# Perceiver layer with expert units: the row store behind unit 2's loads, additions by half unit, blocks closed without GpSimd's drain, evictions ahead of weight splits

### Which function is being tuned?

```python
x = x + xattn(ctx_1024, layernorm(x), ...)    # 32 x 1601 context rows, windows of 16, softmax pooling
x = x + attn(layernorm(x), ...)               # 16 heads, k^T v products, layer norm, output projection
x = x + ffn(layernorm(x), ...)

# ffn: N = 2048 rows, E = 8 experts, TOP_K = 4, I = 512, D = 256
logits = x @ router_weight.T + router_bias
topk_logits, topk_idx = top_k(logits, 4)
combine = zeros((N, E)).at[arange(N)[:, None], topk_idx].set(softmax(topk_logits))
gate, up = split(einsum('nd,ejd->nej', x, gate_up_proj) + gate_up_proj_bias, 2)
gate = minimum(gate, 7.0); up = clip(up, -7.0, 7.0)
act = (up + 1.0) * gate * sigmoid(1.702 * gate)
out = einsum('nei,edi->ned', act, down_proj) + down_proj_bias
y = einsum('ned,ne->nd', out, combine)
```

### What was edited?

The store of `rows` to `out` moves from between unit 1's and unit 2's loads to behind unit 2's rows and the first half of its gate and up weights. The additions of a unit wait for its two halves one after the other, not for both at once. All three blocks close with `no_gpsimd_drain=True`; GpSimd now waits for its last memset in `clear`. In ScalarE's step 0 of a unit, the second eviction of two units earlier comes ahead of the split of the down weights.

```diff
-        block = ctx.enter_context(nc.Block())
+        block = ctx.enter_context(nc.Block(no_gpsimd_drain=True))
@@ clear
         pool.memset(lent, 0.0).then_inc(self.filled, 1)
+        pool.wait_ge(self.filled, 2)
@@ experts, sync
                 if there(u + 1):
                     load_bias(u + 1, 1 - p, expert)
                     weights.load_down(sp, u + 1, expert)
-                if isinstance(u, int) and u == 0:
-                    sp.wait_ge(biased, NTILE // 2)
-                    sp.dma_start(out.rearrange("(t b) s d -> (b s) t d", b=2), rows[:, :, :]).then_inc(out_stored, 16)
                 if there(u + 2):
                     load_x(u + 2, p, first_row)
                     for half in range(2):
                         weights.load_gate_up(sp, u + 2, half, expert)
+                        if u == 0 and half == 0:
+                            sp.wait_ge(biased, NTILE // 2)
+                            sp.dma_start(out.rearrange("(t b) s d -> (b s) t d", b=2), rows[:, :, :])\
+                              .then_inc(out_stored, 16)
@@ experts, gpsimd
             def add(u):
-                pool.wait_ge(s["y"], 2 * (u + 1))
                 if u:
                     pool.wait_ge(added, additions(u))
                 for j in range(TILES[u]):
+                    if j % (TILES[u] // 2) == 0:
+                        pool.wait_ge(s["y"], 2 * u + 1 + j // (TILES[u] // 2))
                     pool.indirect_dma_start(flat, bass.IndirectOffsetOnAxis(ap=token[u % 4][:, j:j + 1], axis=0),
@@ experts, scalar
                     if it == 0:
                         need(act, "down", u, back=2, per=2)
-                        weights.down_high(act, u, p)
                         if there(u - 2):
                             evict(u - 2, p, 1)
+                        weights.down_high(act, u, p)
```

### What does the profiler show before the change?

The page is one execution under the profiler, slowest core; times in us unless marked ns, Lnnn a source line. Parts: engine busy times, 40 slices in busy tenths (PEclk is TensorE's granted clock), DMA queues, the critical chain, the costliest instruction groups (busy, mean ns, idle before and its releaser), DMA issues. The chain is left out here.

```text
span 1280.4 us, 24412 instructions
## 1 busy us (share of the span) xinstructions
PE 1185.0 (93%) x7917; PEld 1067.1 (83%) x7917; DVE 918.9 (72%) x1652; ACT 833.4 (65%) x1465; POOL 383.6 (30%) x413
## 2 busy tenths in 40 slices
PE   7999999999999999999888999937799999999993
PEld 6989999999999999998667777735689889888983
DVE  2477778777777777776647777763688888888882
ACT  2377877878777887877645445513477777767672
POOL 2000000000000000000022455453066686676675
PEclk9999999999999999999989999957899999999997
DMA  4598999999989966565110111122465576576543
GB/s 169 178 270 245 247 248 244 252 239 252 249 243 246 244 207 188 180 196 150 49 50 5 47 50 49 42 89 72 157 158 158 135 171 169 148 173 160 152 114 35
DMA packets 103989, 205.77 MB, mean 161 GB/s; under 512 B 18665, under 2 KB 45553, under 8 KB 103922
## 3 DMA queue, kind: packets, MB, share of 16 engines
q1 hardware_dynamic: 81010, 166.78, 43.2%
q0 software_dynamic: 22912, 38.17, 15.1%
HBM read 164.93 MB, written 42.12 MB: 162 GB/s over the span
## 5 line engine op out<-in xcount | busy, mean ns | idle before, releaser
L493 DVE TENSOR_TENSOR n_lo<-n_raw,n_hi 112x1024 fp32r<-112x1024 f32 x128 | 156.2, 1220 | 14.9 <-ACT n_hi L368 14.7
L631 PE MATMUL ps_m<-v_hi,w_hi 128*128 128x256 f32 x512 | 150.4, 294 | 4.6 <-DVE w_lo L498 4.6
L498 DVE TENSOR_TENSOR w_lo<-ps_v,w_hi 128x512 fp32r<-128x512 f32 x128 | 87.7, 685 | 89.3 <-ACT w_hi L380 89.3
L1475 POOL DMA_DIRECT2D r_xs<-a_bias_row x40 | 24.5, 612 | 411.1 <-PE ps_s L598 411.1
L631 PE MATMUL ps_m<-v_lo,w_hi 128*128 128x256 f32 x512 | 145.1, 283 | 0.0
L631 PE MATMUL ps_m<-v_hi,w_lo 128*128 128x256 f32 x512 | 145.1, 283 | 0.0
L598 PE MATMUL ps_s<-halves,g_hi 128*128 128x404 f32 x512 | 141.5, 357 | 0.2 <-DVE halves L488 0.2
L1814 POOL DMA_INDIRECT out<-e_y,e_token x64 | 116.9, 1827 | 80.0 <-ACT e_y L1867 60.4
L368 ACT ACTIVATE n_hi<-n_raw 112x1024 fp32r<-112x1024 f32 x128 | 135.1, 1055 | 1.1 <-DMA n_raw<-ctxN 1.1
L1888 ACT ACTIVATE stage<-e_ps_u,e_gub 128x512 f32<-128x512 f32 (+1 forms) x96 | 59.3, 618 | 113.9 <-PE e_ps_u L2029 71.0
L488 DVE TENSOR_TENSOR halves<-stage,halves 128x1616 fp32r<-128x1616 f32 x64 | 117.8, 1840 | 14.7 <-ACT halves L361 14.7
(11 more groups left out here) (282 smaller groups left out, 3383.1 us busy)
## 6 DMA issues: line engine op xcount, KB each, us to landing
stage<-ctxT SPq DMA_DIRECT2D x64, 808.0 KB, 7.0
n_raw<-ctxN SPq DMA_DIRECT2D x64, 448.0 KB, 5.9
n_raw<-ctxN SPq DMA_DIRECT2D x64, 384.0 KB, 7.1
e_gu_raw<-gu SPq DMA_DIRECT2D x48, 512.0 KB
r_xs<-a_bias_row POOLq DMA_DIRECT2D x40, 514.0 KB, 4.7
e_dn_raw<-dn SPq DMA_DIRECT2D x24, 512.0 KB, 3.6
e_x_raw<-r_xs SPq DMA_DIRECT2D x16, 514.0 KB, 5.0
rows<-ws_w SPq DMA_DIRECT2D x4, 1024.0 KB, 7.0
```

What stands on the lines that cost most here:

```text
L493: dve.tensor_tensor(n_lo[b][:, :, :], n_raw[c % 2][:, :, b, :], n_hi[b][:, :, :].bitcast(F32), ALU.subtract).then_inc(n_lo_done, 1)
L498: dve.tensor_tensor(w_lo[c % 2][:, :, :, b, :].rearrange("p h k q -> p k h q"), ps_v[b][:, :].rearrange("p (k h q) -> p k h q", k=CT, h=2) ...
L631: mm = pe.matmul(ps_m[:, 0:D], x[:, h, k, :, :], y[:, ft, :], start=c == 0 and h == 0 and k == 0 and i == 0, stop=c == CH - 1 and h == 1 a ...
```

### What were the times without the change?

| what | value |
|---|---|
| median of 3 runs | 1282.7 us (1277.51 to 1285.39) |
| profiled execution, its own time | 1282.15 us, mean granted clock 0.969 |
| its span | 1280.4 us |
| TensorE busy | 1185.0 us (93%) |
| VectorE, ScalarE busy | 918.9 us (72%), 833.4 us (65%) |
| GpSimd busy | 383.6 us (30%) |
| longest wait of TensorE for a unit's rows (`e_ps_x` for `e_x_raw`) | 8.1 us |
| GpSimd's additions (`out`) waiting for ScalarE's evictions (`e_y`) | 60.4 us in 8 waits |

### What happened to the run time?

Change in run time: -1.3%.

| | before | after |
|---|---|---|
| median | 1283.89 us (1277.51 to 1285.39) | 1266.47 us (1264.73 to 1268.01) |
| ratio | | 0.9873, 95% interval 0.9836 to 0.9911 |
| profiled execution, its own time | 1282.15 us | 1268.01 us |
| its span | 1280.4 us | 1266.3 us |

To see where, both spans are cut at the same five events: the start of GpSimd's last scatter, the first turning of rows on TensorE (`e_ps_x`), the first gate group of unit 1, the first gate group of unit 2, and the second down product of unit 21. Starts of matmul groups are those of the chain of waits, where a group that overlaps the one before it begins some 0.16 us later than in the timeline.

The account below looks back on a forecast made before the run. The prediction took TensorE to bound the expert stage, so gains come only at its ends and the block boundary before it: 3.5 + 9 + 4.7 + 1 = 18 us, giving 1265 us, 8 times in 10 between 1258 and 1274.

Parts of the forecast that it names:

- boundary: Block change before the expert stage: without the drain, the first row load waits only for the scatter's landing; 3.5 to 4 us saved.
- steady units: Middle of the expert stage: matmuls run nearly back to back, so moved evictions and earlier additions should be hidden there.
- start: First units of the expert stage: unit 2's rows, issued ahead of the store, land before they are needed; about 10 us.
- tail: Last units: unit 21's additions, half issued early with the split behind, land some 5 us sooner; 4.7 us saved.
- the deduction of 1: Beginning of the experts: some of the 10 us may return as a wait for unit 3's rows; 9 counted.
- The second part of the 10 us: Two groups behind TensorE's wait for unit 2's rows: 2.56 and 2.15 us where later ones need 1.39.
- the last closing: End of the last block: its closing may give 1 us more.
- the 1.04 us of the split: End of the stage: unit 21's additions start only after its second half is evicted, behind a 1.04 us split.
- unit 22's evictions: End of the stage: these take over once unit 21 lands some 5 us sooner, leaving 4.7 us saved.
- The other side: Expert stage: evictions first delay the down-split, VectorE stalls, 24 units lose 1.2 us each; 1294 us; slower had 0.03.

### Why was the prediction right?

It had said 1265 us, between 1258 and 1274, faster by more than 1 per cent with 0.76; the median is 1266.47, down from 1283.89. The main cause: in the kernel before, the rows of unit 2 were loaded behind the store of the residual rows (2 MB) on the same queue, and TensorE stood still for 8.1 us in unit 1 and then took 2.56 and 2.15 us for two matmul groups that take 1.4 otherwise. Moving the store alone took unit 1 from 28.28 to 17.56 us, the largest piece of the gain; moving nothing but that one row load ahead of the store gave 17.81. The store held the load up in two ways: SyncE stood at it from 890.47 to 901.40 us until VectorE had put the bias on the rows, and the load, issued at 902.60, then took 8.59 us instead of 3.45. No run parts the two. An estimate from these times: TensorE wanted the rows at 903.13 us; issued at 902.60 and 3.45 us under way they would still have come 2.9 us late, while issued 18.0 us after the first turning, as in the changed kernel, they would have been in time even with 8.59 us. The missing drains gave about 2.6 us at the boundary and 2.6 at the end, the additions by halves 3.7 us between the last units' matmuls and the last addition.

That the sum came out so near is in part luck: by the traces boundary, start and tail gave 20.8 us where 18.2 were forecast, and the steady units and the first 27 us of the expert stage took back 2.1 that the forecast did not have.

Point by point:

- **TensorE bounds the steady units, so what moves there is hidden.** Nearly. Three units took 45.34 us before and 45.59 after, and from unit 2 to the second down product of unit 21 the kernel lost 1.7 us. The forecast had nothing for this. What lengthened is VectorE's clip of the up values (128x512), from 431 to 494 ns in the mean, on the chain that feeds TensorE once in three units. In the changed kernel 14 of 54 clips fall 0.56 to 0.63 us behind the issue of an addition by GpSimd and take 0.69 to 0.73 us; before, none did. It isn't the late weight split: with the split back in front it stayed at 45.59 us. It isn't the waits by halves alone either: with whole units it was 45.73. Nor is it the store (alone: 45.39) or the drains (put back: 45.56). Each of the two remaining edits shifts the additions against the clips, and either shift is enough: with the split back in front 14 clips were slow, with whole units 21, with the store moved alone none. That reading rests on the coincidence in the traces; no run moved the additions away by itself.
- **Boundary: 3.5 to 4 us, because the first row load must still wait for the scatter to land.** The mechanism was right, the size in part by luck. The load was issued 3.1 us sooner after the last scatter's start (5.13 instead of 8.22), and the first turning of rows on TensorE (`e_ps_x`), which needs that load, came 3.95 us sooner. The landing was put at 3.7 us by the additions and took 5.1; the remaining difference came from the load itself, 3.3 us instead of 4.2. That was not the drain's doing: with the drains put back the load was issued after 7.75 us and took 3.3 as well. So the drain was worth 2.6 us here.
- **Start: 10 us, of which 9 remain, because unit 3's rows may wait behind the store.** The mechanism held, the deduction of 1 did not: unit 1 shortened by 10.7 us. The forecast put the lateness down to the load's place behind the store and did not name the 10.9 us that SyncE waited there before it could issue anything. Unit 3's rows were issued at 911.22 us, 9 us ahead of TensorE's need at 920.17, and no wait for them shows. The second part of the 10 us, the slow groups, is in the granted clock. These are the stretches 907 to 911 and 911 to 915 us in the kernel before (bounds: length, then busy us and count for PE, PEld, DVE, ACT and POOL, granted clock, DMA share, GB/s):

```profile
907.00:911.00 4.00, 0.00 (x0) 0.00 (x0) 0.00 (x0) 0.00 (x0) 0.00 (x0) 0.50 0.91 266
911.00:915.00 4.00, 3.76 (x11) 3.19 (x12) 0.05 (x1) 0.00 (x0) 2.22 (x3) 0.50 0.54 197
```

  and the same bounds in the changed kernel:

```profile
907.00:911.00 4.00, 4.00 (x22) 3.33 (x22) 3.97 (x7) 3.51 (x7) 0.00 (x0) 1.00 1.01 285
911.00:915.00 4.00, 4.00 (x27) 3.65 (x27) 3.06 (x5) 1.44 (x4) 0.00 (x0) 1.00 0.95 322
```

  Before, nothing ran between 907 and 911 us while the DMA engines were 91% busy, and the clock granted there and after it was 0.50, the 1.2 GHz level. After, it is 1.00, 2.4 GHz, throughout. The transfers still fill the DMA engines (share 1.01 from 907 to 911 us), the store among them; it only no longer stands in front of something that TensorE waits for.
- **Tail: 4.7 us, and 1 for the last closing.** The sum was right, the parts were not. From the second down product of unit 21 to the start of the last addition it shortened by 3.7 us (30.92 to 27.22), and the end behind it by 2.5 (6.6 to 4.1). The step that failed is the 1.04 us of the split, counted on top of the early half: with the split back in front the tail took 31.27 us, the same. GpSimd is still issuing the first half's additions (1239.32 to 1243.30) when the second half's eviction ends, at 1241.5, so that eviction isn't awaited. Unit 21's additions landed 3.8 us sooner after the down product (14.5 instead of 18.3), not 5, and unit 22's evictions did not take over: its first half was evicted by 1249.14, and the landing that its additions waited for came at 1249.52. Evicting first helps only where additions wait for whole units; there the last addition starts 29.69 us after the down product instead of 30.92. The last closing was too small by 1.5 us: with the drains back the tail was 2.6 us longer.
- **The other side: evictions first delay the low half of the down weights, 1.2 us for each of 24 units.** It didn't happen. The loss is 1.7 us from unit 2 to the second down product of unit 21, and it remains when the split is put back.

The Trainium skill's page "SBUF — State Buffer", section "Who interferes with whom", says that VectorE in a two-port mode and GpSimd share one pair of ports, and whichever issues first keeps it for the whole instruction. The trace agrees that a clip can lose time beside an addition's issue (0.72 us against 0.42), but not that it is shut out for the whole of it: the clip that starts 0.13 us into a 1.56 us issue is not slowed. In which mode the clip ran, no run shows.

### What carries over to other kernels?

Look at what a store is queued in front of, not at when it goes out: here it went out at nearly the same time as before and unit 1 became 10.7 us shorter, because one small load moved ahead of it. Count both what the store's own wait holds back on the engine that issues it (10.9 us here) and what its transfer adds to the load behind it (8.59 us instead of 3.45). A chain of wait, issue, land at the end of a kernel is shortened by starting its first link on the first half of the data; whatever then still hides behind GpSimd's own issue time (1.9 us for each addition) need not be moved. Closing a block with GpSimd's queue drain costs time where its last DMAs were issued just before: read it as the idle time of the first instruction behind the block, and subtract the landing that the next stage waits for in any case. At the first block's closing, where GpSimd had issued nothing for some 190 us, leaving the drain out gained nothing: from that block's last matmul to the next block's first it took 2.35 us with it and 2.43 without.

### What did the runs show of the hardware?

- The drain held GpSimd for 7.26 us at the block's closing, to 8.2 us after the start of the last scatter, although that scatter lands 5.1 us after its start; without the drain GpSimd went on after 0.93 us. The landing is read in the changed kernel's trace.
- A wait of 8.1 us cost TensorE about 2 us more behind it, as its clock was granted at half level (0.50) when it went on. A wait is not the only occasion: with the drains put back the granted clock was 0.64 from 903 to 907 us, and TensorE was busy throughout.
- VectorE's clip of 128x512 takes 0.42 us, or about 0.7 when it starts some 0.6 us into the issue of one of GpSimd's indirect additions, or 0.6 when it starts 1.16 us into it (seen with whole units). Whether that recurs depends on the phase of the two engines, and phases are steady here: in the changed kernel two clips were hit in every three units, all along the stage.
- How early TensorE's clock was granted at the start of the experts differed between kernels, and the code of that stretch is the same in all of them: 0.61 before and 0.51 after in the stretch 876 to 884 us, 0.79 with the store moved alone, 0.84 with the drains back. It is worth up to 3 us (first turning to unit 1: 26.73 us after, 23.59 with the drains back), and what sets it stays open.
